# One-hots for counting sources: f32 compares in place of pairs of bf16

### What does this kernel compute?

```python
h = jnp.maximum(_layernorm(x, axis=-1), 0.0)
src_norm = jnp.clip(out_deg, 1.0) ** (-0.5)
dst_norm = jnp.clip(in_deg, 1.0) ** (-0.5)
h_src = src_emb * src_norm[:, None]
agg = jax.ops.segment_sum(h_src[edge_src], edge_dst, num_segments=n_dst)
x = x + agg * dst_norm[:, None]
# then two relational layers, 65 types: mean over (node, type), one 64x64 matrix a type,
# conv = relu(sum + h @ root + bias); h = conv + relu(h @ res_W + res_b); x = x + h
```

### What was edited?

The source numbers of a block are kept once each as f32 in place of twice as bf16, and the compares read them, and the row of column numbers, as f32. The one-hots that are written stay bf16.

```diff
-        node_lo = flat(rr)[:, 0:2 * D].bitcast(bf16).rearrange("p (v c b) -> p v c b", v=2, b=2)
-        node_hi = flat(rr)[:, 2 * D:4 * D].bitcast(bf16).rearrange("p (v c b) -> p v c b", v=2, b=2)
+        node_lo = flat(rr)[:, 0:2 * D].rearrange("p (v c) -> p v c", v=2)
+        node_hi = flat(rr)[:, 2 * D:4 * D].rearrange("p (v c) -> p v c", v=2)
...
-                step(V.tensor_copy(node_lo[:, v, :, :], slot_lo.unsqueeze(2).to_broadcast([P, D, 2])))
-                step(V.tensor_copy(node_hi[:, v, :, :], slot_hi.unsqueeze(2).to_broadcast([P, D, 2])))
+                step(V.tensor_copy(node_lo[:, v, :], slot_lo))
+                step(V.tensor_copy(node_hi[:, v, :], slot_hi))
...
-                for to, of, n in ((lo_oh, node_lo, ND), (hi_oh, node_hi, NE // 2)):
+                for to, of, n in ((lo_oh, node_lo, P), (hi_oh, node_hi, NE)):
                     ins = V.tensor_tensor(
-                        to[k % RING].rearrange("p k (n b) -> p k n b", b=2),
-                        iota[:, 0:2 * n].rearrange("p (n b) -> p n b", b=2).unsqueeze(1).to_broadcast([P, CC, n, 2]),
-                        of[:, v, k * CC:(k + 1) * CC, :].unsqueeze(2).to_broadcast([P, CC, n, 2]), ALU.is_equal)
+                        to[k % RING], iota_f[:, 0:n].unsqueeze(1).to_broadcast([P, CC, n]),
+                        of[:, v, k * CC:(k + 1) * CC].unsqueeze(2).to_broadcast([P, CC, n]), ALU.is_equal)
```

### What does the profiler show before the change?

The page is one execution under the profiler, slowest core; times in us unless marked ns, Lnnn a source line. Parts: engine busy times, 40 slices in busy tenths (PEclk is TensorE's granted clock), DMA queues, the critical chain, the costliest instruction groups (busy, mean ns, idle before and its releaser), DMA issues.

```text
span 13261.6 us, 139772 instructions
## 1 busy us (share of the span) xinstructions
PE 5189.5 (39%) x38637; PEld 3604.9 (27%) x38637; DVE 5330.4 (40%) x19849; ACT 2340.7 (18%) x5982; POOL 8122.7 (61%) x8399
## 2 busy tenths in 40 slices
PE   4556666666733333333333333322222222222222
PEld 3434444444522212222222222212111112111112
DVE  6743333333345565655555555511111111111111
ACT  4734434444411111111111111100000000000000
POOL 7345555555456666666666666566666666666666
PEclk5567676776766665666665566655555555555555
DMA  2122222222233333333333333311111111111111
GB/s 74 37 77 91 85 97 86 93 91 87 95 110 124 124 116 118 124 120 117 121 124 117 117 124 123 122 24 24 24 24 24 24 24 24 24 24 24 24 24 33
DMA packets 488154, 1014.58 MB, mean 77 GB/s; under 512 B 193284, under 2 KB 238356, under 8 KB 487284
## 3 DMA queue, kind: packets, MB, share of 16 engines
q1 hardware_dynamic: 226100, 741.76, 15.0%
q0 software_dynamic: 261760, 270.20, 9.9%
HBM read 561.79 MB, written 452.87 MB: 77 GB/s over the span
## 4 chain that ended last, share of the span: by engine, by line
another core or an unknown queue 49%; DVE 25%; PE 13%; issue 9%; ACT 3%; DVEq 1%; DMA 0%; SPq 0%; ACTq 0%; POOL 0%; POOLq 0%
DVE w_raw L1453 7%; PE y_ps L1089 6%; DVE onehot L1445 5%; DVE w_parts L1445 5%; DVE same_more L1453 3%; PE block_ps L1174 3%; ACT scr L899 2%; DVE ystage L1408 2%; PE y_ps L1166 1%; PE sums_ps L1141 1%; DVE w_room L1459 1%; PE signs_ps L1166 1%; DVE step_val L1458 1%; ACT ystage L890 1%
## 5 line engine op out<-in xcount | busy, mean ns | idle before, releaser
L762 POOL DMA_INDIRECT rows<-y_table,idx_st x3234 | 3060.2, 946 | 1893.5 <-issue 1143.5
L762 POOL DMA_INDIRECT w_parts<-y_table,idx_st x3212 | 3041.5, 947 | 1656.8 <-issue 935.2
L762 POOL DMA_INDIRECT rows<-h_table,idx_st x1584 | 1709.6, 1079 | 1277.7 <-PE sums_ps L1141 603.2
L1089 PE MATMUL y_ps<-scr,hT 128*128 128x512 bf16 (+1 forms) x2673 | 832.8, 469 | 2635.5 <-ACT hT L876 1882.7
L1514 DVE TENSOR_SCALAR rr<-rr 128x64 f32<-128x64 f32 x198 | 40.5, 204 | 4437.2 <-remote 4298.7
L866 ACT ACTIVATE idx_st<-edges 128x11 int32 (+1 forms) x735 | 144.9, 213 | 8320.6 <-remote 6594.1
L1276 PE MATMUL sums_ps<-onehot,rows 128*64 128x64 f32 x6468 | 808.1, 286 | 1522.3 <-issue 1453.7
L1276 PE MATMUL sums_ps<-w_parts 128*64 128x64 f32 x6424 | 805.0, 286 | 1500.0 <-issue 1480.9
L890 ACT ACTIVATE ystage<-y_ps 128x512 f32<-128x512 f32 (+1 forms) x1782 | 990.7, 568 | 1624.5 <-PE y_ps L1089 827.8
L1089 PEld LDWEIGHTS y_ps<-scr,hT 128*128 128x128 bf16 x2673 | 283.7, 118 | 3137.6 <-issue 2157.5
L1276 PEld LDWEIGHTS sums_ps<-onehot,rows 128*64 128x64 f32 x6468 | 682.0, 195 | 1669.1 <-issue 1609.7
(11 more groups left out here) (219 smaller groups left out, 7271.6 us busy)
## 6 DMA issues: line engine op xcount, KB each, us to landing
y_table<-ystage SPq DMA_DIRECT2D x396, 768.0 KB
edges<-key_row SPq DMA_DIRECT2D x198, 832.0 KB
y_table<-ystage SPq DMA_DIRECT2D x198, 608.0 KB
w_raw<-key_row SPq DMA_DIRECT2D x99, 832.0 KB
rows<-y_table,idx_st POOLq DMA_INDIRECT x3234
w_parts<-y_table,idx_st POOLq DMA_INDIRECT x3212
rows<-h_table,idx_st POOLq DMA_INDIRECT x1584
rr<-y_table SPq DMA_DIRECT2D x198, 64.0 KB
```

The lines of the kernel that those rows point to most:

```text
L762: pool.indirect_dma_start(out=rows_of(l, u)[:, j, k, 0:D], out_offset=None, in_=table, in_offset=bass.IndirectOffsetOnAxis(ap=idx_of(l, u, ...
L1089: ins = nc.tensor.matmul(y_ps[c % 2][:, 0:n], hT[:, v, a // 2, :], parts_of[l][:, a, c * BANK:c * BANK + n], start=a == 0, stop=a == 2 and ...
```

### How long did it take before?

| | |
|---|---|
| median of 3 runs | 13267.77 us (13259.28 to 13284.73) |
| profiled execution | 13263.42 us, its span 13261.6 us |
| busy TensorE matmul | 5189.5 us, 39% |
| busy VectorE | 5330.4 us, 40% |
| busy ScalarE | 2340.7 us, 18% |
| busy GpSimd | 8122.7 us, 61% |
| one-hots of L1596 | from about 770 to 3536 us of the span |

### Faster or slower?

New time over old: 1.0264, so slower.

The kernel after took 13606.19 us (median of 8 runs, 13591.21 to 13656.23), the kernel before 13263.36 us beside it (8 runs, 13259.22 to 13284.73): a ratio of 1.0264, 95% interval 1.0248 to 1.0279, 343 us slower. The prediction's range ended at 13330 us. The profiled execution took 13620.68 us, its span 13618.8 us, 357 us longer than the span before. VectorE's busy time went from 5330.4 to 5692.5 us. The 357 us lie in the stage that counts: its last reduction, L1568, starts at 4048.9 us in place of 3691.9, its first at 744.6 in place of 765.2.

A forecast was written before the change was run, and what follows sets the result against it. Only chunk 4's added VectorE time was taken to reach the path, through ScalarE: up to 31 us, about half lost in later counting stalls. Forecast 13284 us, range 13245 to 13330; chances 0.14 faster, 0.48 within 0.2%, 0.38 slower.

The forecast's parts named there:

- The price of the f32 form: VectorE's one-hots in the counting stage: 1.22 and 0.98 us in f32, 7.5 us more a step, some 375 us in all.
- Chunks 0 to 3: Four of a step's eight chunks, made ahead before VectorE idles 7.62 us: their added 3.8 us were to vanish there.
- GpSimd's gather: One gather of 5.02 us during seven one-hots, others 0.95: if the bf16 form blocks it, some 4 us a step come free.
- No matmul on gathered rows waits (idle 0.0): TensorE's matmuls on gathered rows never wait and GpSimd waits 448.8 us for them in 37 steps, so GpSimd would only wait longer.
- Chunk 4: Chunk ahead of the norm and the degree's root request: about 0.64 us can reach ScalarE, times 48 steps 31 us.
- The strongest way to slower: In the counting stage every step passes on all of chunk 4's added time, 48 times 0.94 us, giving 13313 us.

### Why was the prediction wrong?

It forecast 13284 us; the kernel took 13606.19 us, a ratio of 1.0264.

The main cause: a compare of two operands in SBUF holds GpSimd's gather until the whole run of one-hots ends, and in f32 that run is nearly twice as long. The run of eight compares made ahead for the next step is 8.2 us long in f32, 4.4 us in bf16; the gather caught in it takes 8.1 to 9.0 us, not 5.02. The gathers behind it come over 3 us later. A step counts a block and then applies the counts in two halves, cut where VectorE starts its third group of one-hots for gathered tiles; some of the late gathers fall into the second half, which grows from 16.5 to 28 or 29 us.

In the kernel after, 18 of 43 steps are of this kind and lose 177 of the 340 us that these steps lose. Another 15 steps with a held gather lose 53 us. The last 10 lose 110 us another way: no gather is held in them, but the count itself takes 34 to 41 us. With f32 in chunks 0 to 3 alone all 43 steps are of the first kind.

Two runs show the cause of the first kind. With GpSimd alone delayed by four fills of a buffer, all one-hots as before, the 24 of 43 steps in which a gather was also held had second halves of 27.86 us, and the 19 others 16.5 us. With VectorE's run as long as in f32 (8.18 us), but broken by sums of one operand so that gathers got through, the kernel took 1.0043 of the time before; with the same four chunks in f32 it took 1.0255.

Point by point:

- The price of the f32 form, forecast as 1.22 and 0.98 us and some 375 us of VectorE in all: right. It was 1226 and 984 ns, and VectorE's busy time grew by 362 us.
- Chunks 0 to 3, whose 3.8 us were to vanish in VectorE's idle time: this failed. For VectorE they nearly vanish (0.4% with the broken run above). But they were judged by VectorE alone; f32 in these four chunks by itself made the kernel 2.55% slower.
- GpSimd's gather, of which the prediction said that some 4 us a step might come free: this is the step that failed outright, in its sign. The long gather was read as an effect of the bf16 form. It is one of the two SBUF operands, in either type: the gather ended 0.82 us after the last one-hot of the run in bf16 and in f32, and with single gaps in a bf16 run it took 1.72 us, one gather for each gap. Other one-hots of VectorE, which compare one tile with a column, hold nothing: 129 gathers that started inside runs of these in the kernel before took at most 1.01 us.
- "No matmul on gathered rows waits (idle 0.0)", so a change of GpSimd's time can't reach the end: the row is still 0.0 after the change, and yet the late gathers cost the time. It shows at other lines: TensorE's idle time before the `y` matmuls went from 59.0 us in 37 steps to 429.4 us in 33.
- Chunk 4, with at most 0.64 us a step for ScalarE: the path was right, the size not. ScalarE's wait for the root's request went from 16.0 us in 37 steps to 59.6 in 33, from 0.43 to 1.81 us a step. The same VectorE time put in as unused sums in chunks 4 to 7 cost 0.2% in all, so this was never the main term. The f32 form in these four chunks, alone, cost 1.6%: in 25 of 43 steps 18 to 22 gathers in place of 11 fell into the count, which took 33 to 41.5 us. These are like the 10 steps with a long count above. Why the f32 form brings them about, and added time doesn't, isn't isolated.
- The strongest way to slower, 13313 us, counted VectorE's time again and no effect on another engine.

The loss of 7.9 us a step comes close to the 7.5 us of VectorE time forecast as added. That is a coincidence: the broken run added as much time ahead of the count as the f32 one-hots there, and cost 0.4%. Nor do the parts add up: chunks 0 to 3 cost 2.55% alone and chunks 4 to 7 cost 1.6%, both together 2.64%.

The Trainium skill, page "SBUF — State Buffer", section "Who interferes with whom", says that a VectorE instruction with two inputs in SBUF contends with a GpSimd instruction that reads SBUF, and that on this chip `tensor_reduce` never does. The traces agree on both: a gather, which reads its index list from SBUF, took 8.28 us across the f32 run in place of 0.94 us, and one gather passed at each sum. The page "VectorE: DVE Perf Modes" of the Trainium skill, section "Mode 2×_1P — pack two bf16 into one 32-bit read", describes the faster rate for 16-bit tensors; the rows agree, with 688 ns in bf16 and 1226 ns in f32 for 1024 columns.

Part of why a gather that comes 3 us later lengthens the second half by 12 us can be read from the traces. In all eight, a second half in which 11 gathers started took 16.4 to 21.1 us (259 of 262; three took 24 to 26 us), and one with 14 to 16 took 26.7 to 29.8 us (all 82): three to five gathers of the group before come ahead of its own eleven. While gathers follow each other without a pause, TensorE's tiles of `y` reach ScalarE late, up to 12 us after their recorded end in the half looked at, and the last of them about 3 us behind the last gather. The lower granted clock (0.70 for 0.80 in two halves compared) came after the first late tiles.

Open: why TensorE's tiles come late then; no run was made on it. The long counts (34 to 41 us) have 19 to 22 gathers where the counts of before have 12 to 14, but there a long count may as well be what lets the gathers in; the order of cause and effect was not tested.

### What carries over to other kernels?

When an instruction on VectorE with two SBUF operands gets longer, look on GpSimd for the operation that starts inside its run, and count the whole back-to-back run, not one instruction. An operation that already stands out (5.02 us among gathers of 0.95) tells that the hold is there; ask whether the change lengthens it before hoping that it goes away. An idle time of 0.0 at the line that uses the data doesn't prove slack: try a delay of the suspected engine by itself, and compare step by step, since the mean over unlike steps showed 1.2% where single steps showed 13%.

### What did the runs show of the hardware?

- A gather caught in a run of eight two-operand compares is held to the end of the run and not of one instruction: it ended 0.81 to 0.83 us beyond the last compare in all 142 cases counted in five traces, in runs of 4.4 us (bf16) and of 8.2 us (f32). One `tensor_reduce` of 1.02 us between compares is enough to let one gather through.
- Delay acts by a jump, not in proportion: with fills of about 3.4 us on GpSimd and no held gather, second halves of applying the counts stay at 16.4 to 16.6 us; with fills and a held gather all but one (24.1 us) are at 26.8 us or more.
- TensorE's tiles of `y` reach ScalarE late while gathers run back to back: of 650 with six or seven gathers started in the 8 us before their recorded (modelled) end, 638 came over 1 us late; of 420 with at most one, none. This is a count over the traces; the cause was not found.
- The same kernel before took 13255.71, 13263.36 and 13442.31 us on the chips that served the runs, 1.4% between the ends; the changes here are smaller than twice that, and only comparisons on one chip are of use.
